# A gated recurrence: the state's sum off its chain, cutting work spread over earlier stages, and two constant products in each step

**Profiler page.** How to read it: one execution, slowest core, us unless ns; L and a number is a source line. 1 busy time by engine, 2 the same in 40 slices (tenths; PEclk the granted TensorE clock), 3 DMA queues, 4 the chain that set the end, 5 groups by cost and what they waited for, 6 DMA issues and landing times. The chain is left out here.

```text
span 4478.3 us, 92241 instructions
## 1 busy us (share of the span) xinstructions
PE 4161.4 (93%) x27042; PEld 2904.3 (65%) x27042; DVE 3743.2 (84%) x4932; ACT 3057.1 (68%) x4202; POOL 2937.5 (66%) x2245
## 2 busy tenths in 40 slices
PE   7877776699999999999999999999999999999994
PEld 6777764466666666666666666666666666666662
DVE  5345558699999999999999999999999999999986
ACT  3333334477777777777777777777777777777771
POOL 2268884566666666666666666666666666666660
PEclk9965558799999999999999999999999999999996
DMA  3011110444444444444444444444444444444441
GB/s 89 0 28 41 42 40 7 131 161 160 160 161 159 164 161 161 160 159 161 160 161 160 163 161 160 160 159 161 161 161 159 164 161 161 160 160 160 161 141 38
DMA packets 287428, 601.86 MB, mean 134 GB/s; under 512 B 112928, under 2 KB 151968, under 8 KB 287264
## 3 DMA queue, kind: packets, MB, share of 16 engines
q1 hardware_dynamic: 286800, 599.88, 39.6%
q10 hardware_dynamic: 592, 1.58, 0.1%
HBM read 569.91 MB, written 31.46 MB: 134 GB/s over the span
## 5 line engine op out<-in xcount | busy, mean ns | idle before, releaser
L1036 POOL TENSOR_TENSOR big<-big,adj_t 128x1024 f32<-128x1024 f32 x1024 | 2426.2, 2369 | 1079.5 <-DVE big L1082 1079.4
L1008 PE MATMUL l_ps_y<-big,adj_t 128*128 128x128 f32 x16384 | 2102.1, 282 | 0.0
L1008 PEld LDWEIGHTS l_ps_y<-big,adj_t 128*128 128x128 f32 x16384 | 1907.3, 192 | 231.8 <-issue 231.8
L1047 ACT ACTIVATE big<-l_ps_v,col 128x1024 f32<-128x1024 f32 x1024 | 1141.8, 1115 | 459.9 <-PE l_ps_v L979 459.9
L1077 DVE SCALAR_TENSOR_TENSOR big<-l_ps_v,b_ln,big 128x1024 f32<-128x1024 f32 x1024 | 1314.2, 1283 | 26.5 <-ACT big L1056 1.1
L1056 ACT ACTIVATE big<-big 128x1024 f32<-128x1024 f32 x1024 | 1084.1, 1059 | 305.5 <-DVE big L1082 305.5
L1089 DVE TENSOR_TENSOR adj_t<-l_ps_rf,wt 128x1024 f32<-128x1024 f32 x1024 | 1247.0, 1218 | 0.0
L979 PE MATMUL l_ps_v<-big,w 64*128 64x512 f32 x4096 | 1160.0, 643 | 4.2 <-ACT big L1053 4.2
L1082 DVE TENSOR_SCALAR big<-big 128x1024 f32<-128x1024 f32 x1024 | 710.2, 694 | 254.4 <-ACT big L1047 248.4
L1053 ACT ACTIVATE big<-l_ps_e 128x512 f32<-128x512 f32 x1024 | 604.6, 590 | 5.6 <-PE l_ps_e L988 5.6
L988 PEld LDWEIGHTS l_ps_e<-big,half 18*128 18x128 bf16 x1024 | 92.5, 90 | 790.0 <-issue 778.6
(11 more groups left out here) (146 smaller groups left out, 2748.9 us busy)
## 6 DMA issues: line engine op xcount, KB each, us to landing
adj_t<-a_rows_dram SPq DMA_DIRECT2D x1024, 512.0 KB, 3.6
e_parts_dram<-gru_cut SPq DMA_DIRECT2D x64, 256.0 KB, 2.6
big<-e_parts_dram SPq DMA_DIRECT2D x1024, 16.0 KB
adj_parts_dram<-l3p_cut SPq DMA_DIRECT2D x96, 64.0 KB, 1.6
big<-adj_parts_dram SPq DMA_DIRECT2D x256, 24.0 KB
a_rows_dram<-big SPq DMA_DIRECT2D x32, 128.0 KB, 1.8
out_dram<-x_all SPq DMA_DIRECT2D x16, 256.0 KB, 2.3
wt<-in_weights_dram ACTq DMA_DIRECT2D x1, 1088.0 KB, 5.1
```

Source lines behind the costliest of these rows:

```text
L1008: last = nc.tensor.matmul(ps_y[:, 0:P], ws[:, u, c], ha[:, u, c], start=s == 0 and j == 0, stop=s == GPB - 1 and j == ROWS - 1)
L1036: nc.gpsimd.tensor_tensor(ha[:, u, :], h[:, u, :], a2[:, u, :], ALU.mult).then_inc(ha_ok, 1)
L1047: nc.scalar.activation(ex[:, u, :], ps_v[:, u, :], ACT.Exp, bias=col[:, C_B1:C_B1 + 1]).then_inc(ev_ok, 1)
```

**Old kernel.**

| what | value |
|---|---|
| time, median of 3 runs | 4483.44 us (4483.22 to 4484.71) |
| profiled execution | 4480.06 us, span 4478.3 us |
| TensorE over the span | busy 4161.4 us (93%) |
| VectorE, ScalarE, GpSimd busy | 3743.2, 3057.1, 2937.5 us |
| TensorE's wait for the first quarter of the adjacency | 10.1 us |
| last VectorE instruction of the load stage | starts 38.37 us, 0.95 us long |
| last ScalarE instruction of L1 | starts 257.81 us, 0.66 us long |
| first instruction of the recurrence | starts 258.74 us |
| granted clock, 100 to 235 us (L1) | 1.00 |
| starts of the W_hm and W_hz products of one step | 451.10 and 451.52 us |
| 512-column bfloat16 product in the fourth layer | 385 ns mean |

**Task.**

```python
seq = jnp.stack([gIr + xr, gIz + xz, gIm + xm], axis=0)   # per node, from the graph and x
def step(h, a):
    r = jax.nn.sigmoid(a_r + h @ W_hr + b_hr)
    z = jax.nn.sigmoid(a_z + h @ W_hz + b_hz)
    m = jnp.tanh(a_m + r * (h @ W_hm + b_hm))
    h = (1.0 - z) * m + z * h
    return (h, h)
_, out = jax.lax.scan(step, h0, seq)                      # 128 steps
...
# fourth layer: g = jnp.exp(coeff * (e - offsets) ** 2), e = adj
```

**Change tried.**

- The h addition of a step moves ahead of the next step's work on VectorE. The r product takes `zh` and `om`, the two halves of h, one after the other into the same bank; the m and z products still wait for h.
- 1-z is a second sigmoid on ScalarE with scale -1, and no longer a subtraction on VectorE. The copy of the third gate and the store of h move behind the tanh.
- Behind the seeds of the next step TensorE multiplies a tile of ones with itself (bfloat16, 512 columns), twice, into a bank of its own that nothing reads.
- Of the 64 graphs to cut, GpSimd does 7 in the load stage, 24 in L1 and 33 in the recurrence. `cut_graph` has the nine steps that stood in the recurrence's block.
- In L1 the normalised x is written in place, without the tile `x1` and GpSimd's copy back; the loops of GpSimd and TensorE there are unrolled.

```diff
+        LOADS = 4
+        E_STEPS = 9
+        def cut_graph(pool, c, part, temps, step, n, before_write):
+            u, rest, sq, re = temps
+            done = E_STEPS * n
+            if n >= 1:
+                pool.wait_ge(step, done)
+            nc.gpsimd.tensor_scalar(u[:, :], at(adj_t, c), per_width, -MIDDLE, ALU.mult, ALU.add).then_inc(step, 1)
+            pool.wait_ge(step, done + 1)
+            nc.gpsimd.tensor_scalar(u[:, :], u[:, :], U_LOW, U_HIGH, ALU.max, ALU.min).then_inc(step, 1)
+            pool.wait_ge(step, done + 2)
+            before_write()
+            nc.gpsimd.tensor_copy(part[U_1], u[:, :]).then_inc(step, 1)
+            pool.wait_ge(step, done + 3)
+            nc.gpsimd.tensor_tensor(rest[:, :], u[:, :], part[U_1], ALU.subtract)
+            nc.gpsimd.tensor_tensor(sq[:, :], part[U_1], part[U_1], ALU.mult)
+            nc.gpsimd.tensor_tensor(re[:, :], u[:, :], part[U_1], ALU.add).then_inc(step, 1)
...
+            pool.wait_ge(step, done + 8)
+            nc.gpsimd.tensor_tensor(part[RE_3], re[:, :], part[RE_2], ALU.subtract).then_inc(step, 1)
+        CUT_LOAD = range(0, min(7, B // LOADS))
+        CUT_L1 = range(CUT_LOAD.stop, CUT_LOAD.stop + 24)
+        CUT_GRU = range(CUT_L1.stop, B)
...
+                for n, c in enumerate(CUT_LOAD):
+                    sp.wait_ge(cut_step, E_STEPS * (n + 1))
+                    sp.dma_start(e_parts[c].rearrange("t j i -> j t i"), cut[:, n % 2, :, :]).then_inc(cut_out[n % 2], 16)
                 sp.wait_ge(s_x, 16)
                 for c in range(LOADS):
                     sp.wait_ge(s_at[c], 16)
+                for u in range(2):
+                    sp.wait_ge(cut_out[u], 16 * ((len(CUT_LOAD) + 1 - u) // 2))
+            @block.gpsimd
+            def _(pool):
+                pool.wait_ge(s_at[0], 16)
+                for n, c in enumerate(CUT_LOAD):
+                    def free():
+                        if n >= 2:
+                            pool.wait_ge(cut_out[n % 2], 16 * (n // 2))
+                    cut_graph(pool, c, [cut[:, n % 2, a, :] for a in range(E_PARTS)], cut_t, cut_step, n, free)
...
-            x1, x1t, gt = (tmp(n, [P, 2, 2 * P]) for n in ("x1", "x1t", "gt"))
+            x1t, gt = (tmp(n, [P, 2, 2 * P]) for n in ("x1t", "gt"))
             proj = tmp("proj", [P, 2, 2, 3 * P])
+            cut_t = [tmp("cut_" + n, [P, P]) for n in ("u", "rest", "sq", "re")]
+            cut = tmp("cut", [P, E_PARTS, P], BF16)

...
             def _(pool):
-                def body(g, u, live):
-
-                    if is_later(g, 2):
+                n = 0
+                for g in range(PAIRS):
+                    u = g % 2
+                    if g >= 2:
                         pool.wait_ge(a_ok, g - 1)
-                    pool.wait_ge(n_ok, g + 1)
                     nc.gpsimd.tensor_tensor(apart(gt[:, u, :]), apart(duo(adj_t, g)), twice(wt[:, OFFD, :]), ALU.mult).then_inc(g_ok, 1)
-                    nc.gpsimd.tensor_copy(duo(x_all, g), x1[:, u, :]).then_inc(cp_ok, 1)
-                run_steps(pool, PAIRS, 0, body)
+                    if g % 4 != 3 and n < len(CUT_L1):
+                        def free():
+                            if n >= 1:
+                                pool.wait_ge(cut_out, 16 * n)
+                        cut_graph(pool, CUT_L1[n], [cut[:, a, :] for a in range(E_PARTS)], cut_t, cut_step, n, free)
+                        n += 1
...
-                        if is_later(g, 2):
-                            dve.wait_ge(t_ok, g - 1)
-                            dve.wait_ge(cp_ok, g - 1)
-                        normalise2(x1[:, u, :], g).then_inc(n_ok, 1)
+                        normalise2(duo(x_all, g), g).then_inc(n_ok, 1)
...
+            ps_warm = cx.enter_context(nc.psum_tensor("gru_ps_warm", [P, 512], F32))
+            warm = ones_bf[:, :].unsqueeze(1).to_broadcast([P, 4, P])
...
+                nc.vector.memset(om[:, 1, :], 0.0)
+                nc.vector.memset(zh[:, 1, :], 0.0)
                 nc.vector.memset(h[:, 1, :], 0.0).then_inc(init_ok, 1)
                 dve.wait_ge(init_ok, 1)

-                def body(t, u, live):
-                    both = 2 * t + 2 if isinstance(t, int) else dve.snap(2 * t + 2)
+                def add_up(t, u):
+                    dve.wait_ge(zh_ok, t + 1)
+                    dve.wait_ge(om_ok, t + 1)
                     if is_later(t, 2):
                         dve.wait_ge(kept, t - 1)
+                    nc.vector.tensor_tensor(h[:, u, :], om[:, u, :], zh[:, u, :], ALU.add).then_inc(h_ok, 1)
+                def body(t, u, live):
+                    if is_later(t, 1):
+                        add_up(t - 1, 1 - u)
                     dve.wait_ge(r_s, t + 1)
                     dve.wait_ge(m_mm, t + 1)
                     nc.vector.scalar_tensor_tensor(t1[:, u, :], ps_m[:, u, 0:B], col[:, C_HM:C_HM + 1], r[:, u, :],
@@ -501,14 +579,14 @@
                     dve.wait_ge(t1_ok, t + 1)
                     nc.vector.tensor_tensor(t2[:, u, :], t1[:, u, :], g_m[:, u, :], ALU.add).then_inc(t2_ok, 1)
                     dve.wait_ge(z_s, t + 1)
-                    nc.vector.tensor_tensor(omz[:, u, :], ones_b[:, :], z[:, u, :], ALU.subtract).then_inc(from_z, 1)
-                    nc.vector.tensor_tensor(zh[:, u, :], z[:, u, :], h[:, 1 - u, :], ALU.mult).then_inc(from_z, 1)
-                    dve.wait_ge(from_z, both)
+                    if is_later(t, 1):
+                        dve.wait_ge(h_ok, t)
+                    nc.vector.tensor_tensor(zh[:, u, :], z[:, u, :], h[:, 1 - u, :], ALU.mult).then_inc(zh_ok, 1)
+                    dve.wait_ge(omz_s, t + 1)
                     dve.wait_ge(m_s, t + 1)
                     nc.vector.tensor_tensor(om[:, u, :], omz[:, u, :], m[:, u, :], ALU.mult).then_inc(om_ok, 1)
-                    dve.wait_ge(om_ok, t + 1)
-                    nc.vector.tensor_tensor(h[:, u, :], om[:, u, :], zh[:, u, :], ALU.add).then_inc(h_ok, 1)
                 run_steps(dve, P, 0, body)
+                add_up(P - 1, (P - 1) % 2)

             @block.scalar
             def _(act):
@@ -518,20 +596,34 @@
                     act.wait_ge(h_ok, t + 1)
                     nc.scalar.copy(dst, h[:, u, :]).then_inc(kept, 1)

+                def fetch(t, u):
+                    src = gate(act, t, 2)
+                    if is_later(t, 2):
+                        act.wait_ge(t2_ok, t - 1)
+                    nc.scalar.copy(g_m[:, u, :], src).then_inc(gm_ok, 1)
                 def body(t, u, live):
                     act.wait_ge(r_mm, t + 1)
                     nc.scalar.activation(r[:, u, :], ps_r[:, u, 0:B], ACT.Sigmoid).then_inc(r_s, 1)
-                    if is_later(t, 2):
-                        act.wait_ge(t2_ok, t - 1)
-                    nc.scalar.copy(g_m[:, u, :], gate(act, t, 2)).then_inc(gm_ok, 1)
+                    act.wait_ge(z_mm, t + 1)
+                    nc.scalar.activation(z[:, u, :], ps_z[:, u, 0:B], ACT.Sigmoid).then_inc(z_s, 1)
+                    nc.scalar.activation(omz[:, u, :], ps_z[:, u, 0:B], ACT.Sigmoid, scale=-1.0).then_inc(omz_s, 1)
+                    act.wait_ge(t2_ok, t + 1)
+                    nc.scalar.activation(m[:, u, :], t2[:, u, :], ACT.Tanh).then_inc(m_s, 1)
                     if is_later(t, 1):
                         keep(t - 1, 1 - u)
-                    act.wait_ge(z_mm, t + 1)
-                    nc.scalar.activation(z[:, u, :], ps_z[:, u, 0:B], ACT.Sigmoid).then_inc(z_s, 1)
-                    act.wait_ge(t2_ok, t + 1)
-                    nc.scalar.activation(m[:, u, :], t2[:, u, :], ACT.Tanh).then_inc(m_s, 1)
+                    if not (isinstance(t, int) and t == P - 1):
+                        fetch(t + 1, 1 - u)
                 nc.scalar.preload_act_table_set("sigmoid_and_others")
-                run_steps(act, P, 0, body)
+                fetch(0, 0)
+                for t in range(4):
+                    body(t, t % 2, None)
+                with act.Fori(2, P // 2 - 1) as i:
+                    for u in range(2):
+                        body(2 * i + u, u, None)
+                for t in range(P - 2, P):
+                    body(t, t % 2, None)
                 keep(P - 1, (P - 1) % 2)

             @block.tensor
@@ -545,14 +637,20 @@
                 pe.wait_ge(init_ok, 1)

                 def body(t, u, live):
-                    before = h[:, 1 - u, :]
+                    if is_later(t, 1):
+                        pe.wait_ge(zh_ok, t)
+                    nc.tensor.matmul(ps_r[:, u, 0:B], wt[:, WHR, :], zh[:, 1 - u, :], start=False, stop=False)
+                    if is_later(t, 1):
+                        pe.wait_ge(om_ok, t)
+                    nc.tensor.matmul(ps_r[:, u, 0:B], wt[:, WHR, :], om[:, 1 - u, :], start=False, stop=True).then_inc(r_mm, 1)
                     if is_later(t, 1):
                         pe.wait_ge(h_ok, t)
```

(88 more changed lines are left out.)

**Estimate beforehand.** The recurrence's chain of 128 serial steps was taken as the bound: 400 us falling to 285, 115 less, with 16 us given back in the load and 5 in L1, net 94: 4390 us, 8 in 10 between 4345 and 4440.

**Outcome.** Change in run time: +1.8%.

The changed kernel takes 4562.17 us (median of 4 runs, 4556.86 to 4564.9) and the kernel before 4484.07 us: a ratio of 1.0176, 95% interval 1.0163 to 1.0189. It is 1.8% slower. The profiled execution took 4556.86 us, with a span of 4555.1 us.

The account below looks back on a forecast made before the run.

Parts of the forecast that it names:

- If the constant products hold the clock at 2.4 GHz: Recurrence, TensorE: at a clock held at 2.4 GHz, a product takes 0.39 instead of 0.69 us.
- The step at full clock: Recurrence: a step takes 2.05 us, or about 2.3 while GpSimd cuts (90 steps), 285 us in all, 115 less.
- the way from the end of `om` to t1: Recurrence step: h addition (0.26 us), then W_hm product with two hand-overs (0.05 + 0.39 + 0.05), 0.75 us.
- TensorE's queue as the price on the other side: Recurrence, rival: clock stays at 1.2 GHz, 3.4 us a step, 35 us more, kernel 4539 us; chance of slower 0.07.
- The load stage, forecast 16 us longer: Load stage: seven cuts from 10.1 us at 6.28 us each plus a store, end near 56 instead of 39.3 us.
- L1, forecast 5 us longer: L1, the stage given 24 cuts: they about fill GpSimd, costing 5 us.
- The h addition off the end of the step's chain: Recurrence: the h addition, 0.26 us with its wait, leaves the chain's end and runs beside the first products.
- GpSimd in VectorE's way: Recurrence: h additions of 0.34 and 0.23 us, read as GpSimd's cutting slowing VectorE; one cut takes 6.28 us, two steps.

**Why the prediction was wrong.**

The forecast was 4390 us, 94 us less than before; measured were 4562 us, 78 us more. Of the 172 us between the two, 133 lie in the recurrence (115 us less forecast, 18 more measured) and 41 in the load stage and L1 (21 and 61.6). **The main cause is that two constant products a step are too few to keep TensorE's clock up in the recurrence.** The granted clock stayed at 0.50 (1.2 GHz) there, as before the change, and at that clock the two products are only 0.86 us more in a queue that sets the step: 3.29 us a step where it was 3.13. Taken out, they gave 76 us back (4486 us). Doubled to four a step, they lifted the clock to 1.00 and the kernel ran in 4455 us, 107 us faster with more work in it. The second cause is the cutting work moved ahead of the recurrence: it lengthened the load and L1 by 61.6 us, and with all of it back the kernel took 4494 us.

**"If the constant products hold the clock at 2.4 GHz".** This is the step that failed: the forecast let two constant products a step hold the full clock. It was put as a condition and then taken as the likeliest case, on no row: of the kernel before, rows showed a clock of 1.00 in L1 and 0.50 in the recurrence, and none showed how much work of which kind separates them. The run with eight products in the first four steps settles that it was not the start: the clock was at 1.00 when the steps of two began, and had fallen within three of them. With the cuts back in the recurrence two products kept the clock for some 23 us after the stage's start, and lost it. Idle time is not what kept the clock at half: the changed kernel's TensorE was busy for 100.00 of 100 us at 0.50, and with four constant products for 95.85 of 100 us at 1.00. Whether idle time brings the fall from full clock is not shown: in the two stretches in which two products lost it TensorE was idle for 0.83 of 10 and 0.62 of 5 us, more than with four, and no run parts the idle time from the number of products. The Trainium skill, in "TensorE: Matmul & The Clock Gate", section "Part 1: The HAM clock gate", puts it so: "the default state is throttled, and activity releases the throttle." The trace does not agree if activity is read as a busy queue; with four and eight constant products in place of two it does.

**The step at full clock, forecast at 2.05 us alone and 2.3 beside GpSimd.** With the clock at 1.00 (four constant products) it was 2.35 and 2.50. The mechanism was right: there the chain sets the step, TensorE's h product starting 0.05 us after h is done. The term that was too small is the way from the end of `om` to t1, forecast at 0.75 us: the h addition is done 0.42 and 0.63 us after `om` in alternate steps, not 0.26, and from h to t1 it is 0.59 us, not 0.49. The two extra products matter little: in the nine steps in which two of them ran at full clock beside GpSimd, a step took 2.47 us.

**TensorE's queue as the price on the other side: 3.4 us a step, 4539 us.** This rival, the clock staying at 1.2 GHz ("slower" had a chance of 0.07), is what happened: 3.29 us a step and 4562 us. That its time is only 23 us short is partly luck, since two errors offset: the load stage and L1 cost 41 us more than it assumed, and the recurrence 17 less (35 us more forecast, 18 measured). Its 0.45 us for a constant product was an estimate; measured were 0.43.

**The load stage, forecast 16 us longer.** It was 31.5. The sum counted seven cuts one after the other from 10.1 us. It left out that their stores are issued behind the load of x on SyncE: the first store, issued at 17.96 us, took 19.9 us to land, 15.73 of them in its issue, and GpSimd, which needed its buffer, stood still for 14.38 us, nearly the whole of the 15.5 us that were missed. Whether the loads ahead in the same queue held it or DMA engines that were all busy was not tried.

**L1, forecast 5 us longer.** It was 30.1. GpSimd was to be about full with 24 cuts; it was over-full. The figures of before already say so: 24 cuts of 6.28 us and GpSimd's 32 products of 0.73 us are 174 us, in a stage of 165.7 whose last 8 us GpSimd has no part in. To these came 18.3 us of waits, since each cut waits for the store of the cut before it, which shares its one buffer; GpSimd was at work or waiting for 188 of the stage's 195.8 us. That the buffer is behind the waits is read from the trace; a second buffer was not tried.

**The h addition off the end of the step's chain.** The reordering of the recurrence pays, as forecast. Without the constant products, at the same clock of 0.50 and with cuts at work, the step was 2.76 us where it was 3.13, and the recurrence 348.7 us where it was 406.2; but the load and L1 took those 57 us back, and the kernel ended at 4486 us, level with before (ratio 1.0007, interval 0.9998 to 1.0017). How much of this is the addition and how much the move of 1-z to ScalarE was not separated.

**GpSimd in VectorE's way.** The forecast took from two unequal additions (0.34 and 0.23 us) that GpSimd's cuts slow VectorE. The runs agree, and the effect is small: without the constant products a step took 2.76 us beside the cuts and their stores and 2.63 without them, a VectorE instruction 0.29 and 0.24 us.

**What to carry to other kernels.**

Work added to keep TensorE's clock up pays only if the clock is seen to rise: read the granted clock of the stage itself, and if it stays at half, either add more or take all of it out, since at half clock each added product is charged double in the queue (0.43 us here, and 0.22 at full clock). More than enough costs again: eight products a step took 2.99 us where four took 2.50. TensorE's busy share says nothing here, and neither does a clock that is high at the start of a stage. Before work is moved to an engine with idle time, add to its own time the waits that it brings along, here a store issued while a long load was under way and a single buffer shared by successive pieces.

**What the runs showed of the hardware.**

TensorE stayed at 1.2 GHz for some 420 us while its records left no idle time, and ran at 2.4 GHz in the same loop with two more 512-column products in each step, in which it was idle for 4% of a stretch. More work per step made the step shorter: 3.29 us with two products, 2.50 with four; with eight it was 2.99. Two products a step kept the clock at 1.00 for some 23 us in one run and, by the windows, for about 7 us in another before it fell. The Trainium skill, in "Trainium Kernel Development and Optimization", section "Performance Expectations", calls matmul busy time a bad metric for how close a kernel is to its roofline; these rows agree, with 425 records in a stretch that is 100% busy and 639 in one that is 96% busy; here it is the clock that parts the two, while that section gives the pipelining of matmuls as its reason.
